# Selective scan on one core: the rows' projection split differently, the kept sum and the tables moved

**Trace summary.** How to read it: one execution, slowest core, us unless ns; L and a number is a source line. 1 busy time by engine, 2 the same in 40 slices (tenths; PEclk the granted TensorE clock), 3 DMA queues, 4 the chain that set the end, 5 groups by cost and what they waited for, 6 DMA issues and landing times. The chain is left out here.

```text
span 4781.6 us, 77472 instructions
## 1 busy us (share of the span) xinstructions
PE 4145.8 (87%) x29088; PEld 3649.1 (76%) x29088; DVE 3584.3 (75%) x3228; ACT 2970.9 (62%) x4882; POOL 3052.5 (64%) x1453
## 2 busy tenths in 40 slices
PE   8879989999988988998988998857999996099994
PEld 4468878888878888888888888746888876099994
DVE  5769999999999999999999999932333336177773
ACT  5567677677677677677677677543444444076772
POOL 0059999999999999999999999900000000644445
PEclk9989999999999999999999999976999997599996
DMA  3356676666666666776666676642100001355653
GB/s 115 167 201 233 215 236 231 216 230 231 225 228 228 224 226 225 229 236 222 227 228 222 231 235 212 202 176 90 65 10 5 9 10 37 125 214 207 218 215 112
DMA packets 288160, 857.04 MB, mean 179 GB/s; under 512 B 29290, under 2 KB 108018, under 8 KB 278882
## 3 DMA queue, kind: packets, MB, share of 16 engines
q1 hardware_dynamic: 270178, 747.75, 46.5%
q0 software_dynamic: 17664, 105.02, 6.0%
HBM read 766.67 MB, written 85.98 MB: 178 GB/s over the span
## 5 line engine op out<-in xcount | busy, mean ns | idle before, releaser
L948 POOL TENSOR_TENSOR sc_hc<-sc_hst,sc_crow 128x1024 f32<-128x1024 f32 x704 | 1655.6, 2371 | 120.1 <-DVE sc_hst L999 106.3
L999 DVE TENSOR_TENSOR_SCAN sc_hst<-sc_da,sc_ring 128x1024 f32<-128x1024 f32 x704 | 1587.6, 2276 | 99.4 <-ACT sc_ring L851 36.5
L712 PE MATMUL sc_ring<-sc_table,sc_ut 128*128 128x128 f32 x10240 | 1288.7, 281 | 56.1 <-DVE sc_hc L1007 33.2
L712 PEld LDWEIGHTS sc_ring<-sc_table,sc_ut 128*128 128x128 f32 x10240 | 1224.5, 196 | 91.8 <-issue 90.9
L736 PE MATMUL sc_yps<-keep_identity,sc_hc 128*128 128x128 f32 x8192 | 1039.9, 276 | 220.5 <-POOL sc_hc L948 220.5
L736 PEld LDWEIGHTS sc_yps<-keep_identity,sc_hc 128*128 128x128 f32 x8192 | 915.6, 142 | 340.0 <-POOL sc_hc L948 259.2
L851 ACT ACTIVATE sc_da<-sc_dt,sc_nega 128x1024 f32<-128x1024 f32 x704 | 804.7, 1143 | 379.5 <-DVE sc_hst L999 378.6
L941 POOL TENSOR_TENSOR sc_dbx<-sc_dtx,sc_brow 128x1024 f32<-128x1024 f32 x320 | 759.4, 2373 | 260.5 <-DVE sc_dtx L980 260.5
L999 DVE TENSOR_TENSOR_SCAN sc_ring<-sc_ring,sc_dbx 128x1024 f32<-128x1024 f32 x320 | 729.2, 2279 | 48.3 <-POOL sc_dbx L941 44.1
L851 ACT ACTIVATE sc_ring<-sc_dt,sc_nega 128x1024 f32<-128x1024 f32 x320 | 355.7, 1112 | 244.0 <-DVE sc_hst L999 184.8
L1007 DVE TENSOR_TENSOR sc_hc<-sc_ring,sc_crow 128x1024 f32<-128x1024 f32 x320 | 391.9, 1225 | 28.7 <-issue 14.1
(11 more groups left out here) (222 smaller groups left out, 5333.2 us busy)
## 6 DMA issues: line engine op xcount, KB each, us to landing
sc_crow<-scratch_rows SPq DMA_DIRECT2D x1024, 512.0 KB, 4.9
sc_brow<-scratch_rows SPq DMA_DIRECT2D x80, 512.0 KB, 5.2
sc_src<-scratch_xc SPq DMA_DIRECT2D x64, 512.0 KB, 5.6
scratch_sorted<-so_zero SPq DMA_DIRECT2D x40, 256.0 KB, 5.2
mo_xr<-scratch_sorted SPq DMA_DIRECT2D x40, 256.0 KB, 2.8
scratch_y<-mo_yo SPq DMA_DIRECT2D x40, 256.0 KB
scratch_sz<-fr_sz SPq DMA_DIRECT2D x4, 2048.0 KB, 6.6
scratch_xc<-fr_xco SPq DMA_DIRECT2D x4, 2048.0 KB, 7.5
```

The costliest lines, as they stand in the source:

```text
L712: mm = pe.matmul(out[:, t * P:(t + 1) * P], ut[:, g % 2, t, :], table[:, r, t, :], start=True, stop=True)
L948: pool.tensor_tensor(hc[:, U % HCS, :], hst[:, grank(U) % HS, :], crow[:, U % CRING, :], ALU.mult).then_inc(s_hg, 1)
L999: dve.tensor_tensor_scan(ordered(out), ordered(decay), ordered(inputs), 0.0, ALU.mult, ALU.add).then_inc(s_h, 1)
```

**Starting point.**

| | before |
|---|---|
| time, median of 3 runs | 4780.82 us (4780.71 to 4780.96) |
| profiled execution | 4783.45 us, its span 4781.6 us |
| TensorE, matmul busy | 4145.8 us (87%) |
| VectorE busy | 3584.3 us (75%) |
| GpSimd busy | 3052.5 us (64%) |
| ScalarE busy | 2970.9 us (62%) |
| scans on VectorE (L999) | 704 of 2276 ns and 320 of 2279 ns |
| output products on VectorE (L1007) | 320 of 1225 ns |
| output products on GpSimd (L948) | 704 of 2371 ns |
| table operations on ScalarE (L806) | 1280, 412.3 us busy |

**Task.**

```python
xs = jnp.concatenate([xhw, jnp.flip(xhw, -1)], axis=1)          # 4 directions
xdbl = jnp.einsum('bkdl,kcd->bkcl', xs, w_xproj)                # the rows' projection
dts = xdbl[:, :, :R]; Bs = xdbl[:, :, R:R + N]; Cs = xdbl[:, :, R + N:]
dt = softplus(jnp.einsum('bkrl,kdr->bkdl', dts, w_dt) + b_dt[None, :, :, None])
A = -jnp.exp(A_log)

def step(h, inp):
    x_l, dt_l, B_l, C_l = inp
    da = jnp.exp(dt_l[..., None] * A)
    h = da * h + (dt_l * x_l)[..., None] * B_l[:, :, None, :]
    y = jnp.einsum('bkdn,bkn->bkd', h, C_l)
    return (h, y)
...
ys = ys + Ds[None, :, :, None] * xs
y = ys[:, 0] + untr(ys[:, 1]) + jnp.flip(ys[:, 2], -1) + untr(jnp.flip(ys[:, 3], -1))
```

**Patch.** Three constants of the scan stage and the place of one sum differ. The second half of the projection stands behind units 9 and 10 of its group rather than 6 and 7; with it move its copy out of the ring (two units later) and its place in the ring's order. The kept sum of those groups stands behind unit 6 rather than 11. The tables begin at unit 0 and are spread over 28 units rather than 25 from unit 3, so that they end at the same unit. The program also moves the wait of the source loads from `SUM_AT_XP` to `SUM_AT` (8), the later of the two places now.

```diff
@@ -442,8 +442,8 @@
-    DT_AT, DELTA_AT, PRODUCT_AT, TURN_AT, XP_AT, BT_AT, TAB_AT, TAB_SPAN = 1, 5, 8, 10, (3, 6), 12, 3, 25
-    SUM_AT, SUM_AT_XP = 8, 11
+    DT_AT, DELTA_AT, PRODUCT_AT, TURN_AT, XP_AT, BT_AT, TAB_AT, TAB_SPAN = 1, 5, 8, 10, (3, 9), 12, 0, 28
+    SUM_AT, SUM_AT_XP = 8, 6
@@ -627,7 +627,7 @@
                 if n == 4 and g >= 1 and g + SRC - 1 < NG:
                     sp.wait_ge(s_dtx, g)
-                    sp.wait_ge(s_ns, NST * (g - 1) + SUM_AT_XP + 1)
+                    sp.wait_ge(s_ns, NST * (g - 1) + SUM_AT + 1)
```

**Predicted.** VectorE was taken to set the pace in the scan stage, the only stage affected. A projection loss of 4 to 7 us and a tables gain of 2 to 4 us summed to about +3 us: 4784 us, likely between 4774 and 4797.

**After the run.** Run time stayed within half a per cent, up by 0.22%.

| | before | after |
|---|---|---|
| median of 15 runs each, taken together | 4780.63 us (4776.93 to 4783.91) | 4790.04 us (4788.01 to 4797.01) |
| span of the profiled execution | 4781.6 us | 4787.4 us |
| ratio after to before | | 1.0022, 95% interval 1.0014 to 1.0030 |

What follows compares the result with a forecast made beforehand.

Steps and rivals of the forecast that it cites:

- the likeliest case: Whole kernel: time within 0.2% of before, chance 0.64, against 0.13 for faster and 0.23 for slower.
- 4 to 7 us of loss by the projection: Scan stage, seven groups with a projection: each loses about 0.5 to 1 us net, 4 to 7 us in all.
- the second term: Tables on ScalarE: starting at unit 0 shrinks VectorE's waits for decays, a gain of 2 to 4 us over 15 sets.
- the 1.70 us before the scan of unit 10: VectorE in projection groups: this wait at the projection's second half goes once that half is at 9 and 10, gaining 1.70 us.
- the turn would wait for the product of unit 11: TensorE in projection groups: 5.3 us of work follows that product, one 2.3 us scan hides part, unit 13 waits about 3.1 us.
- the three waits of 0.3 to 0.4 us: Projection groups, after unit 14: these should go, cutting the 1.4 us net loss to about 0.5 to 1 us per group.
- the one on the tables: ScalarE: tables begun at 0 use gaps beside drain and softplus, taking 0.3 us from each later unit; 2 to 4 us gained.
- The slower end of the forecast: Scan stage: unit 13's wait kept in full, 7 x 1.55 us, plus decays delayed, 15 x 0.3 us, gives 4796 us.
- its second half: Scan stage: the earlier tables also delay decays by 0.3 us per set, over 15 sets.

**Why the prediction was right in its range and wrong in its likeliest case.**

The forecast was 4784 us with 4774 to 4797, most likely within 0.2% of before; measured were 4790.04 us, ratio 1.0022 (1.0014 to 1.0030), just outside that. The range held it; the likeliest case did not occur. In its terms, 4 to 7 us of loss by the projection and 2 to 4 us of gain by the tables were forecast; the projection's groups lose 7.5 us, and the tables lose about 3 us instead. That the wrong sign of the second term did not leave the range is due to its small size and the width of the range. The main cause of the loss is the order of TensorE's work behind a ring of three tiles: with the second half of the projection at units 9 and 10, the turn of u must wait for VectorE's product of unit 11, and the projection's second part stands behind the turn, ahead of the inputs that VectorE's scan of unit 13 needs. That scan waits 3.57 us in each of seven groups. With nothing but the second part put ahead of the turn on TensorE, and its copy ahead of the turn's copy on ScalarE, the wait was 1.71 us and the kernel took 4779.57 us, 1.0001 of before.

1. That the 1.70 us before the scan of unit 10 would vanish was right: after the change units 9 and 10 run without a gap. (What the prediction calls a kept sum behind the second part is the ordinary sum over states, L736; in the kernel before the kept sum comes only at unit 11.)
2. That the turn would wait for the product of unit 11 and the part, a sum and the inputs would follow, was right in mechanism and a little small in size: 5.3 us of work were reckoned from the product's end, and it was 2711.61 - 2705.95 = 5.66 us, above all because the inputs took 2.02 us and not 1.8. The wait was 3.57 us, not 3.1 (5.3 less the scan's 2.3 is 3.0 rather than 3.1, which changes nothing).
3. Of the three waits of 0.3 to 0.4 us behind it that should go, two went; the third stayed at 0.38 us. Each projection group became 1.08 us longer, where 0.5 to 1 was forecast, 7.5 us in all for 4 to 7. With the tables left as they were before the change, the kernel was 7.3 us above before.
4. The step that failed is the one on the tables: starting them at unit 0 was to use gaps of ScalarE at no cost and win 2 to 4 us. The gain came: waits for a decay like the one of 0.59 us shrank to 0.35, and each of the fifteen groups behind one that begins a set is about 0.3 us shorter, some 4.5 us in all. The cost, put at nothing, was larger. ScalarE does have gaps in units 0 and 1 (its wait for the pre-activation fell from 1.58 to 0.70 us and Abs started no later). In unit 2 it has nearly none: 0.9 us of table work stands between Relu and Exp of the softplus, whose logarithm GpSimd waits for. GpSimd, busy for nine tenths of the stage like VectorE, started its delta 0.54 us later and handed this on: VectorE's scan of unit 8 waits 0.33 us for GpSimd's input, and groups that begin a set of tables are about 0.5 us longer, fifteen times, some 8 us. The tables alone measured 4784.31 us, 4.5 above before, with an interval that touches no change; the whole change without them was 3.0 below the changed kernel; and with only unit 2 kept free of tables it took 3.3 us more than before instead of 9.4.
5. The slower end of the forecast (4796 us: the new wait kept in full and decays delayed by the tables) lay as far from the measured time as the middle, 6 us each, and its second half named the wrong victim. It is not the decays that come late but the softplus.

The kernel with the half moved alone, the kept sum still behind unit 11, took 4798.71 us, 11.7 us more than with the sum behind unit 6 (4787.05 us, tables as before in both). So the early sum is a gain of this change. It no longer follows the inputs of unit 13: with it left there, the first three groups with a projection are 1.69 us longer than before instead of 1.08. And with it at unit 6 TensorE idles 1.55 us before the turn, not 2.29, and the granted clock stayed at 1.00 in all seven groups; with it behind unit 11 the clock fell to 0.50 in four of the seven, which are 3.1 to 3.4 us longer than before.

The 3.3 us that remain when unit 2 is free of tables are accounted for by the two parts together: the projection's groups are 7.5 us longer than before, and the fifteen groups behind a table group give back 0.3 us each, 4.5 us, which leaves 3.0. Left open are why the clock fell in four of seven equal groups, and whether the exchange of order with the tables begun at unit 3 is faster than before; that kernel was not run.

**What to carry to other kernels.**

Where engines share a ring of buffers that is handed out in program order, moving one piece of work changes what every later piece waits for: write down the order of the ring around the new place, and look for any work that now stands behind a deep wait and ahead of an input of the pacing engine. Work that needs no wait belongs ahead of the one that does, here worth 10 us for an exchange of order. And a gap of an engine is free only up to the next result that another saturated engine waits for: 0.9 us put between two steps of a short chain cost 0.54 us each time, though the engine was 62% busy.

**What the runs showed of the hardware that had not been expected.**

Leaving TensorE less to do made its next work slower. With the half alone moved, it was busy for 3.04 of 5.70 us, idled 2.29 us in one piece, and then had a granted clock of 0.50 (1.2 of 2.4 GHz): a turn of 0.93 us took 1.76, a part of 1.72 us took 2.32. In the changed kernel it idles 1.55 us at the same place and its clock stays at 1.00. This came in four of seven groups of the same code, so a wait before a critical chain can cost more than its length; in the other three the same idle time and the same busy time were followed by a turn at full clock. The last sum of the stage shows the same spread: behind an idle time of 3.52 us it took 1.09 us before the change and 1.94 us (granted clock 0.52) after it. Also, executions of the same kernel before lay between 4772.31 and 4787.25 us (27 runs), more than the effect that was looked for. The seven groups with a projection agreed to 0.01 us within a trace and told the causes apart where single times could not; groups of one kind without a projection differ by about 2 us (43.09 to 45.32 us in the kernel before for g % 8 == 0), where a stray wait of about 2 us falls into some of them.
